# Unread matmuls in TensorE's waits, a bias added by the loading DMA, and an earlier first spread, in a four-part sequence model

**Profiler page.** One profiled execution on the slowest core, in us unless ns is written; L12 is line 12 of the kernel. 1 busy time (PEld: TensorE's weight loads), 2 busy tenths in 40 slices (PEclk: granted clock), 3 DMA queues, 4 the chain that ended last, 5 costly groups with the idle time before them and its releaser, 6 DMA issues.

```text
span 1612.8 us, 24939 instructions
## 1 busy us (share of the span) xinstructions
PE 1496.4 (93%) x9524; PEld 804.5 (50%) x9524; DVE 1050.8 (65%) x1846; ACT 815.4 (51%) x1448; POOL 315.7 (20%) x227
## 2 busy tenths in 40 slices
PE   4777798997999999999999999999999999999996
PEld 2333373443467333333333333333344888888884
DVE  6655465323666799999999999998047324242424
ACT  2333230134232688888888888888921222222221
POOL 3333400010010466665663000000000000000000
PEclk9778899998999899999999999999999999999998
DMA  9000200158783644444444333330375101010010
GB/s 299 1 1 0 78 2 26 53 165 241 189 269 154 140 96 99 101 101 101 101 101 75 62 62 62 62 62 10 80 199 166 53 0 53 1 50 3 1 53 26
DMA packets 90216, 137.13 MB, mean 85 GB/s; under 512 B 9777, under 2 KB 52913, under 8 KB 90097
## 3 DMA queue, kind: packets, MB, share of 16 engines
q1 hardware_dynamic: 83048, 110.09, 27.6%
q0 software_dynamic: 6912, 25.17, 5.3%
q10 hardware_dynamic: 136, 0.28, 0.1%
HBM read 92.52 MB, written 42.99 MB: 84 GB/s over the span
## 4 chain that ended last, share of the span: by engine, by line
PE 53%; DVE 23%; issue 16%; POOL 3%; DMA 3%; ACT 1%; SPq 1%; DVEq 0%; POOLq 0%; ACTq 0%
DVE mx L1129 19%; PE psum L1665 11%; PE psum L1678 6%; PE psum L1604 5%; PE psum L1477 4%; PE psum L1465 3%; PE psum L1644 3%; PE psum L1519 3%; PE psum L1590 3%; POOL rstd L561 2%; PE psum L1508 2%; PE psum L1509 2%; PE psum L1510 2%; PE psum L1352 2%; PE psum L1458 1%
## 5 line engine op out<-in xcount | busy, mean ns | idle before, releaser
L1129 DVE TENSOR_REDUCE mx<-psum 128x1 f32<-128x512 f32 x1024 | 636.0, 685 | 63.9 <-PE psum L1477 63.9
L786 ACT ACTIVATE probs<-psum 128x512 f32<-128x512 f32 x1024 | 554.4, 597 | 81.3 <-PE psum L1590 41.3
L1477 PE MATMUL psum<-kst,qst 48*128 48x512 f32 x1024 | 376.5, 455 | 9.1 <-DVE mx L1129 9.1
L1590 PE MATMUL psum<-qst,kst 50*128 50x512 f32 x1024 | 375.2, 456 | 0.0
L1604 PE MATMUL psum<-probs,vg 128*32 128x256 f32 x4096 | 328.5, 393 | 0.0
L1477 PEld LDWEIGHTS psum<-kst,qst 48*128 48x128 f32 x1024 | 152.6, 185 | 228.6 <-issue 193.5
L1665 PE MATMUL psum<-x3h,tern_sb 128*128 128x512 f32 x512 | 199.3, 389 | 0.8 <-DVE x3l L1256 0.8
L1665 PE MATMUL psum<-x3l,tern_sb 128*128 128x512 f32 x512 | 199.2, 389 | 0.0
L1604 PEld LDWEIGHTS psum<-probs,vg 128*32 128x32 f32 x4096 | 81.1, 108 | 176.3 <-issue 98.2
L1590 PEld LDWEIGHTS psum<-qst,kst 50*128 50x128 f32 x1024 | 156.1, 185 | 20.5 <-ACT probs L786 10.4
L1285 DVE SCALAR_TENSOR_TENSOR hid<-psum,pc,sg 128x512 f32<-128x512 f32 x64 | 48.0, 751 | 176.2 <-ACT sg L818 176.2
(11 more groups left out here) (207 smaller groups left out, 1571.6 us busy)
## 6 DMA issues: line engine op xcount, KB each, us to landing
qk_dram<-parts SPq DMA_DIRECT2D x16, 1024.0 KB, 4.3
wabs<-tern POOLq DMA_DIRECT2D x24, 512.0 KB, 5.9
qst<-qk_dram SPq DMA_DIRECT2D x96, 128.0 KB, 4.7
kst<-qk_dram SPq DMA_DIRECT2D x96, 128.0 KB, 7.5
wraw<-tern POOLq DMA_DIRECT2D x24, 512.0 KB, 3.9
v_dram<-vpad SPq DMA_DIRECT2D x16, 512.0 KB, 3.5
vg<-v_dram SPq DMA_DIRECT2D x16, 512.0 KB, 7.2
x1t<-x_feat SPq DMA_DIRECT2D x4, 1024.0 KB, 10.6
```

Of the source, the lines that this page charges most:

```text
L786: nc.scalar.activation(probs[GH * (kt % 2) + 2 * p + r][:, a * HALF:a * HALF + HALF], psum[:, score_bank(c, e), :], ACT.Exp, scale=DK ** - ...
L1129: nc.vector.tensor_reduce(mx[c % 2][:, j, qt, a:a + 1], psum[:, max_bank(c, m), :], AX.X, ALU.max).then_inc(mx_read, 2)
L1477: mm(psum[:, max_bank(c, m), :], qst[c % 3][k, p, P * qt:P * qt + P], kst[c % 3][k, p, a * HALF:a * HALF + HALF], start=True, stop=True).t ...
L1590: mm(psum[:, score_bank(c, e), :], kst[c % 3][k, p, P * kt:P * kt + P], qst[c % 3][k, p, a * HALF:a * HALF + HALF], start=True, stop=True) ...
```

**Timings so far.**

| | before |
|---|---|
| median of 3 runs | 1613.18 us |
| profiled execution, its own time | 1614.57 us |
| its span | 1612.8 us |
| busy in the span: PE, DVE, ACT, POOL | 1496.4, 1050.8, 815.4, 315.7 us |
| mean granted clock of TensorE | 0.963 |
| granted clock, 100 to 120 us | 0.85 |
| granted clock, 120 to 140 us | 0.81 |
| granted clock, 220 to 240 us | 1.00 |
| time of one layer (spread to spread, 98.71 to 136.33 us) | 37.6 us |
| xres loaded by one transfer: issued, size, us to landing | 16.72 us, 4096 KB, 18.8 |

**Reference program.**

```python
h = einsum('blv,dv->bld', x, Win) + bin
for each of 4 layers:
    y = silu(layernorm(h, l1w, l1b))
    y = sconv(y, pr + 1j * pi, lr + 1j * li)   # decaying complex exponentials, a causal convolution
    h = h + y * scl
    y = layernorm(h, l2w, l2b)
    y = silu(y @ w1.T + b1_) @ w2.T + b2_
    h = h + y
h = layernorm(h, lnl_w, lnl_b)
x = _layernorm(x + h @ Wout.T + bout)
```

**Patch.** The layers' program on TensorE gets unread matmuls of 256 columns (`keep_clock`): five ahead of a layer's `ln_spread(2i, 1)`, six ahead of `ln_spread(2i+1, 0)`, and two behind that. They write a bank whose content is read no more at that time. The output bias is no longer added on GpSimd: the bias row is spread over `xres` by a transfer, and x is then added to it by an accumulating transfer that GpSimd issues in layer 0. In layer 0 the first half's spread stands between the chunks of the second half's input projection, and `ln_var(0, 1)` and `ln_scale(0, 1)` get the places that they have in the other layers. In layers 1 to 3 ScalarE runs `first_norm(i, 1)` ahead of `square(2i+1, 0)`.

```diff
--- before.py
+++ after.py
@@ -344,7 +344,7 @@
             sp.dma_start(w2t[:, :, :, :], w2.rearrange("i (c f) d -> f i c d", c=FC)).then_inc(ld_w, 16)
             for b in range(B):
                 sp.dma_start(wout_sb[DH * b:DH * b + DH, b, :], wout).then_inc(ld_bw, 16)
-            sp.dma_start(xres[:, :, :], x_tok.rearrange("(t p) d -> p t d", p=P)).then_inc(ld_xres, 16)
+            sp.dma_start(xres[:, :, :], prow[:, R_BOUT:R_BOUT + D].unsqueeze(1).to_broadcast([P, NT, D])).then_inc(ld_xres, 16)
             sp.dma_start(main_sb[:, :, :], main_w.rearrange("(k p) n -> p k n", p=P)).then_inc(ld_bw, 16)
             sp.dma_start(ag_sb[:, :, :], ag_w.rearrange("(k p) n -> p k n", p=P)).then_inc(ld_bw, 16)
             sp.dma_start(lorab_sb[:, :], lora_b).then_inc(ld_bw, 16)
@@ -560,10 +560,6 @@
                 pool.wait_ge(var_ready[s], n + 1)
                 nc.gpsimd.tensor_tensor(rstd8[s][:, :], var8[s][:, :], mhalf[:, 0:8], ALU.pow).then_inc(rstd_ready[s], 1)
 
-            def bias_tiles(n0, n1):
-                for t in map(tile_at, range(n0, n1)):
-                    nc.gpsimd.tensor_tensor(xres[:, t, :], xres[:, t, :], pr[:, R_BOUT:R_BOUT + D], ALU.add).then_inc(xres_biased, 1)
-
             pool.wait_ge(ld_const, 48)
             for i in range(NL):
                 for n in (2 * i, 2 * i + 1):
@@ -571,11 +567,9 @@
                         ln_rstd(n, s)
                 if i == 0:
                     pool.wait_ge(ld_xres, 16)
-                pool.wait_ge(z_ready[1], 2 * i + 2)
-                bias_tiles(3 * i, 3 * i + 3)
+                    pool.dma_start(xres[:, :, :], x_tok.rearrange("(t p) d -> p t d", p=P), accum_op=ALU.add).then_inc(xres_biased, 16)
             for s in range(2):
                 ln_rstd(2 * NL, s)
-            bias_tiles(3 * NL, NT)
 
             def rstd_tiles(r):
                 for q in range(4):
@@ -684,11 +678,8 @@
                         table_products(9, 1)
                     square(2 * i, 1)
                     copy_centered(2 * i, 1)
-                    square(2 * i + 1, 0)
-                    first_norm(i, 1)
-                else:
-                    first_norm(i, 1)
-                    square(2 * i + 1, 0)
+                first_norm(i, 1)
+                square(2 * i + 1, 0)
                 copy_centered(2 * i + 1, 0)
                 if 0 < i < NL - 1:
                     table_products(8, i + 1)
@@ -983,7 +974,6 @@
                     extend_alone(7, 0)
                     square_unit(8)
                     extend_alone(8, 0)
-                    ln_var(0, 1)
                     ln_scale(0, 0)
                     square_unit(9)
                 else:
@@ -994,19 +984,15 @@
                     ln_scale(2 * i, 0)
                 rotate_in(i, 0)
                 scan_re(i, 0)
-                if i > 0:
-                    ln_var(2 * i, 1)
+                ln_var(2 * i, 1)
                 scan_im(i, 0)
                 rotate_re(i, 0)
-                if i == 0:
-                    ln_scale(0, 1)
                 rotate_im(i, 0)
+                if i == 1:
+                    extend_with_products(9, 1)
+                ln_scale(2 * i, 1)
                 if i == 0:
                     extend_with_products(9, 0)
-                else:
-                    if i == 1:
-                        extend_with_products(9, 1)
-                    ln_scale(2 * i, 1)
                 add_scan(i, 0)
                 rotate_in(i, 1)
                 ln_var(2 * i + 1, 0)
@@ -1057,8 +1043,8 @@
                 for t in range(f, f + 4):
                     nc.vector.tensor_scalar(xres[:, t, :], xres[:, t, :], mv[:, t, 0:1], rstd[:, t:t + 1], ALU.subtract, ALU.mult).then_inc(tile_ready, 1)
 
+            dve.wait_ge(xres_biased, 16)
             for q in range(4):
-                dve.wait_ge(xres_biased, 4 * q + 4)
                 ln_tiles(0, q, proj_done)
 
 
@@ -1327,13 +1313,14 @@
             mm = nc.tensor.matmul
             pe.wait_ge(ld_win, 16)
 
-            def in_projection(s):
+            def in_projection(s, chunks=range(KC)):
                 pe.wait_ge(ld_x[s], 32)
-                for k in range(KC):
+                for k in chunks:
                     for b in range(B):
                         t0 = b * L + s * HALF
                         last = mm(ps_c[s][DH * b:DH * b + DH, :], win_sb[:, k, :], xt[:, k, t0:t0 + HALF], start=(k == 0), stop=(k == KC - 1))
-                last.then_inc(inproj[s], 1)
+                if KC - 1 in chunks:
+                    last.then_inc(inproj[s], 1)
 
             def ln_center(n, s):
                 pe.wait_ge(h_ready[s], n + 1)
@@ -1383,11 +1370,20 @@
                         last = mm(ps_c[s][DH * b:DH * b + DH, :], w2t[:, i, c, :], g[s][:, c, b, :], start=(c == 0), stop=(c == FC - 1))
                 last.then_inc(down_done[s], 1)
 
+            def keep_clock(n):
+                for _ in range(n):
+                    mm(ps_f[1][1][:, 0:HALF // 2], center, pr[:, 0:HALF // 2], start=True, stop=True)
+
             in_projection(0)
             pe.wait_ge(ld_const, 48)
             ln_center(0, 0)
             ln_sums(0, 0)
-            in_projection(1)
+            in_projection(1, range(2))
+            ln_spread(0, 0)
+            in_projection(1, range(2, KC))
+            keep_h(0, 0)
+            ln_center(0, 1)
+            ln_sums(0, 1)
             for i in range(NL):
                 if i > 0:
                     ln_center(2 * i, 0)
@@ -1398,16 +1394,14 @@
                     keep_h(i, 0)
                     ln_center(2 * i, 1)
                     ln_sums(2 * i, 1)
-                else:
-                    ln_center(0, 1)
-                    ln_sums(0, 1)
-                    ln_spread(0, 0)
-                    keep_h(0, 0)
+                keep_clock(5)
                 ln_spread(2 * i, 1)
                 center_scan(i, 0)
                 keep_h(i, 1)
                 ln_sums(2 * i + 1, 0)
+                keep_clock(6)
                 ln_spread(2 * i + 1, 0)
+                keep_clock(2)
                 center_scan(i, 1)
                 if i == 0:
                     pe.wait_ge(ld_w, 48)
```

**Effect.** The kernel now needs 1.2% less time.

| | before | after |
|---|---|---|
| median | 1613.38 us (4 runs) | 1597.17 us (4 runs, 1590.49 to 1601.3) |
| ratio, 95% interval | | 0.9881 [0.9838, 0.9924] |
| span of the profiled execution | 1612.8 us | 1595.1 us |
| busy in the span: PE, DVE, ACT, POOL | 1496.4, 1050.8, 815.4, 315.7 us | 1502.1, 1045.8, 815.0, 295.4 us |
| mean granted clock | 0.963 | 0.979 |

The marker is worth having, since the rest of the kernel varies by itself: from the marker to the end of the span it took 1426.5 us before and 1425.5 after, and 1420.8 to 1435.2 in the five experiments, whose program is the same there but for the last four bias additions on GpSimd.

The account below looks back on a forecast made before the run. It took the first network's layers as bound by a chain through one tensor at a time: matmul, variance, GpSimd's power, spread, scan. Sum: 11.9 + 0 + 3.4 - 0.7 = 14.6 us, so 1598.5 us; range 1591 to 1608.

Parts of the forecast that it names:

- The price of the two waits: Layers 1 to 3: half clock costs 2.6 us at the first wait, 1.4 at the second; 3 x 4.0 = 11.9 us.
- the unread matmuls end ahead of the power: Both waits: five take 2.1, six 2.6 us at full clock, end 1.1 us ahead and delay nothing.
- the route that the prediction gave for a slower kernel: Both waits: clock falls, unread matmuls outlast them by 1.0 and 1.4 us, pair adds 1.7; 1626 us, chance 0.04.
- Layer 0: Layer 0's new order: y about a microsecond earlier, second half about 1.4 us later, second wait gives 1.4 back: 0.
- The later power of the second half: Layer 0: variance behind the scan, power 2.55 instead of 1.64 us, spread ahead of center_scan; about 1.4 us later.
- the second wait: Layer 0: the second wait gives 1.4 us back, bringing the layer's sum to 0.
- The bias: Additions delay layer 0's next variance about 2.3 us and the power in layers 1 and 2 by 0.6 each; removed: 3.4.
- The price of the transfer's issue: GpSimd: issuing the accumulating transfer may take back a microsecond; the sum takes off 0.7 us.

**Why the prediction was right, and where two of its steps were off.**

The prediction was 1598.5 us, in a range of 1591 to 1608; the kernel takes 1597.17 us, before 1613.38. That is 1.2% less, and to more than 1% the prediction had given a chance of 0.36, to a change within 1% 0.6. **The main cause is TensorE's clock.** In each layer TensorE stood still twice, in layer 2 for 3.26 and 3.69 us, until GpSimd had its power, and came back at half clock, 1.2 of 2.4 GHz (granted clock 0.50 from 115 to 117 us). The unread matmuls fill most of both waits. With them the granted clock from 100 to 150 us is 1.00 instead of 0.86, and a layer takes 32.9 instead of 37.6 us. With the unread matmuls alone added to the kernel before, the first network's last power started at 171.32 us instead of 186.26, and the kernel's ratio was 0.9883 [0.9809, 0.9957]; with the whole change it is 169.63 us and 0.9881 [0.9838, 0.9924]. With the whole change less the unread matmuls it was 181.20 us and 0.9984 [0.9944, 1.0024].

The Trainium skill says in "TensorE: Matmul & The Clock Gate", What's actually happening: "the default state is throttled, and activity releases the throttle." This case agrees: matmuls that nobody reads, on data that does not matter, kept the spread at 1.09 us where it took 1.98.

Step by step:

- **The price of the two waits was right.** It was put at 2.6 us for the first (the spread and the matmuls of center_scan behind it, all on TensorE's path) and 1.4 for the second, where waiting for VectorE's im_p hides a part; 4.0 per layer. In layer 2 the first shrank from 11.17 to 8.48 us (2.7) and the second from 10.25 to 8.74 (1.5): 4.2, from the start of one spread to the start of the next. The run without the unread matmuls gives 4.0 per layer over three layers.
- **That the unread matmuls end ahead of the power was right in layers 2 and 3, and by luck in layer 1.** Five stand in a layer's first wait, six in its second, two more (the pair) behind that. In layer 2 the five and the six end 1.0 us early. But in layer 1, where ScalarE puts two table products ahead of the square and TensorE waits 1.4 to 1.7 us for it, four other executions with unread matmuls ran the five wholly or mostly at half clock: 3.84 to 4.09 us instead of 2.40, and the spread came 0.8 to 1.1 us behind its power. This is the route that the prediction gave for a slower kernel, in small: one wait of eight, and one microsecond.
- **Layer 0 was right in its sum, and one of its steps did not come true in the profiled execution.** It was to gain and lose nothing, and from the network's first power to the layer's last one it is 33.2 us before and after. Its new order puts the first half's spread into the middle of the second half's input projection, and the second half's variance behind the scan. The step said that the second half's projection is pushed back 1.1 us and that ScalarE's y comes about a microsecond earlier with the early spread. The y came 0.47 us later (32.40 against 31.93). TensorE, with the spread inside the projection, waits 2.09 us for the power there and does most of the rest of the projection at half clock, 3.15 us for 8 instructions. Whether the clock falls there changes from one execution to the next: with the bias additions put back the wait was 2.32 us, the rest took 2.98 and y came at 32.77; with no unread matmuls, and with only the pair left out, the waits were 1.30 and 1.92 us, the rest took 1.89, and y came at 30.76 and 30.88, the microsecond earlier that was predicted. The later power of the second half then cost 1.6 us, expected 1.4 (the next power started at 46.06 instead of 44.50), and the second wait gave 1.75 back (11.99 to 10.24).
- **What the prediction did not see is that layer 0's new order costs 2 to 3 us beside the unread matmuls.** With layer 0's old order and all the rest, its second norm's last power started at 53.22 us instead of 56.30, and with the unread matmuls alone added to the kernel before at 53.98. With the new order and no unread matmuls it is 55.77, against 56.49 in the kernel before. So each of the two gains something in layer 0 alone (0.6 us and 2.5 us or more, from the first power on), and together they gain nothing.
- **The bias was right.** Expected were 3.4 us; from layer 0 to layer 1 the powers moved together by 2.3, and the delays in layers 1 and 2 went, 0.5 us each: 3.3. With the additions put back alone the last power started at 173.97 us, 4.3 later; 0.4 of that was lost before the first power and 0.7 by unread matmuls at half clock in layer 1. The cause is that VectorE's products with two inputs slow down beside GpSimd's additions, 1.62 us against 0.55, and that the next variance stands behind them in VectorE's program. The Trainium skill's "GPSIMD Engine Reference", Key points, says that GpSimd shares its interfaces to SBUF with VectorE, and that they contend where an instruction of VectorE has two inputs in SBUF. The trace agrees: with the additions gone the same products take 0.55 us.
- **The price of the transfer's issue did not fall due.** The text allowed a microsecond for it and the sum took off 0.7. The issue took 2.34 us on GpSimd, and the next variance was ready only 3.77 us after its end. The transfer landed 25.9 us after its issue, some 90 us ahead of its first reader.

The sum was 14.6 us; the last power of the first network starts 16.6 us earlier. Of the 2.0 us between them 0.7 are the waits of layers 1 to 3 (12.6 instead of 11.9), 0.7 the issue that cost nothing, 0.4 the first stretch of layer 1 (9.08 to 8.66 us from spread to spread, as two matmul pairs on TensorE, `keep_h` and the next centering, run at full clock there), and 0.2 were there at the first power already (23.12 against 23.34), ahead of anything that the prediction added up. The 0.7 us of the waits are luck: in the runs in which layer 1's five went at half clock and the pair stood, the waits gave 11.6 to 11.9. ScalarE's new order in layers 1 to 3, which the sum left out, gives nothing in layers 2 and 3: with the unread matmuls alone the powers there follow each other as with everything but the transfer of the bias, to 0.02 us.

The parts do not add up singly, either. Undone one at a time, the unread matmuls are worth 11.6 us, the bias 4.3 and layer 0's order minus 2.0: 13.9 together, not 16.6. The last two figures hold 0.7 and 1.0 us of layer 1's half clock, and single executions differ by as much elsewhere: up to layer 0's last power the two kernels with its old order and the unread matmuls run the same program, and they took 29.8 and 30.7 us from the first power to it.

Left open is what decides, from one execution to the next, whether the clock falls in layer 0's projection and ahead of layer 1's five, and which of layer 0's moved instructions costs the time. Open is also why the rest of the kernel, whose program changed only in where the last bias additions are, takes 1420.8 to 1435.2 us behind the first network from one execution to the next. Since that is about as much as the change gains, a single whole time decides nothing here.

**What to carry to other kernels.**

Where TensorE waits a few microseconds for a power or another engine, look at the first matmul behind the wait: if it takes twice its usual time, the wait costs more than its length, and unread matmuls into a free bank can give that back, as they did here. Size them at full clock to end ahead of the wait's end (here by a microsecond), and look whether some start at half clock, for then they outlast the wait. Keep large additions off GpSimd while VectorE has products with two inputs in SBUF on the path, and test a reordering together with the rest and alone: here one gained 0.6 us alone and lost 2 to 3 beside the unread matmuls.

**What the runs showed of the hardware.**

- The clock can fall behind a gap that is much shorter than the waits of 3.3 and 3.7 us. In layer 1 TensorE stood still for 1.43 to 1.72 us and ran the sums of squares (1.0 to 1.3 us), and in four executions out of five the five unread matmuls behind them ran wholly or mostly at half clock; in the profiled execution of the whole change, with 1.72 us, they did not. In layer 0's projection the matmuls behind 2.09 and 2.32 us of standing still ran mostly at half clock (3.15 and 2.98 us for 8 instructions), those behind 1.30 and 1.92 us at full (1.89 us).
- Each of three VectorE products of 128x384 with two inputs took 1.5 to 1.6 us beside GpSimd additions of 128x512, which took 1.5 us each, and 0.55 us without them.
- GpSimd's power of 128x8 took 1.64 us alone (the network's first one 1.8) and 2.54 beside VectorE's scans, before and after alike.
- An accumulating transfer of 4096 KB took 25.9 us from issue to landing with 202 to 208 GB/s in the windows of 65 to 80 us, the plain broadcast of as many bytes 17.9 us among the other loads, the plain load that it replaced 18.8.
